# Which engine divides the attention outputs by their softmax denominators

## The edit

The multiplication of a group's output with its reciprocal denominators, 128 partitions by 512 elements, is issued by VectorE at the step `norm` and no longer by GpSimd, with the same waits and the same place in the list of steps. Its semaphore is now `v_att`, and everybody who waited for `g_att` waits for that. Nothing else differs.

```diff
@@ tensor_program, late()
                     elif c == 31:
-                        t.wait_ge(g_att, NG - 3 + k)
+                        t.wait_ge(v_att, NG - 3 + k)
@@ vector_program
+        def normalize(gi):
+            h, qc = gi // 4, gi % 4
+            v.wait_ge(a_rcp, gi + 1)
+            v.wait_ge(a_pv, gi + 1)
+            if h == NH - 1:
+                v.wait_ge(t_proj, N_PROJ)
+                dst = rows(qc, h)
+            else:
+                dst = ATTN[gi % 2][:]
+                if gi >= 2:
+                    v.wait_ge(l_att[gi % 2], 16 * (gi // 2))
+            v.tensor_tensor(dst, PVS[gi % 2][:], RDB[gi % 2][:], op=ALU.mult).then_inc(v_att, 1)
@@ vector_program, the walk over the steps
             elif x[0] == "acc":
                 accumulate(x[1])
+            elif x[0] == "norm":
+                normalize(x[1])
             elif x[0] == "abs":
                 absolute(x[1], x[2])
@@ scalar_program, output() and reciprocal()
             if gi >= 2:
-                s.wait_ge(g_att, gi - 1)
+                s.wait_ge(v_att, gi - 1)
@@ sync_program, the store of ATTN
-                    y.wait_ge(g_att, gi + 1)
+                    y.wait_ge(v_att, gi + 1)
@@ gpsimd_program
-        def normalize(gi):
...
-            g.tensor_tensor(dst, PVS[gi % 2][:], RDB[gi % 2][:], op=ALU.mult).then_inc(g_att, 1)
...
-            elif x[0] == "norm":
-                normalize(x[1])
```

More of the change, by code:

```diff
@@ L232, in build_nc @@
     t_pv, a_pv = sem("t_pv"), sem("a_pv")
-    v_sum, v_acc, v_accb, g_att = sem("v_sum"), sem("v_acc"), sem("v_accb"), sem("g_att")
+    v_sum, v_acc, v_accb, v_att = sem("v_sum"), sem("v_acc"), sem("v_accb"), sem("v_att")
     v_abs, a_sgn, v_cs = sem("v_abs"), sem("a_sgn"), sem("v_cs")
@@ L607, in vector_program @@
         v.wait_ge(v_cs, 2)
-        v.wait_ge(g_att, NG)
+        v.wait_ge(v_att, NG)
         for j in range(2):
@@ L905, in sync_program @@
                     attention_output(1, q)
-        y.wait_ge(g_att, NG)
+        y.wait_ge(v_att, NG)
         y.wait_ge(a_ring, N_RING)
```

## What the kernel has to compute

```python
x = L0_attn_x                                        # (8, 2048, 4096), float32
q, k, v = x @ wq.T, x @ wk.T, x @ wv.T               # 32, 8, 8 heads of 128; rotary embedding on q and k
scores = jnp.einsum('bhqd,bhkd->bhqk', q, k) / math.sqrt(HD)
scores = jnp.where(causal, scores, jnp.finfo(scores.dtype).min)
probs = jax.nn.softmax(scores, axis=-1)
out = jnp.einsum('bhqk,bhkd->bhqd', probs, v)        # then (B, S, H) @ wo.T
x = _layernorm(x + out @ wo.T)
row_scale = jnp.clip(jnp.mean(jnp.abs(weight), axis=1), 1e-08, None)
f = jnp.einsum('bsi,oi->bso', x, jnp.sign(weight / row_scale[:, None])) * row_scale * scale_param
x = _layernorm(x + jnp.nan_to_num(f))
```

## The kernel as it stood

| | |
|---|---|
| median of 3 runs | 3861.13 us (3848.64 to 3864.44) |
| profiled execution, its time | 3855.35 us |
| its span on the slowest core | 3853.8 us (cores: 3838.6 to 3853.8) |
| granted TensorE clock, mean of a core | 0.982 to 0.984 |
| busy share of the span: TensorE, VectorE, ScalarE, GpSimd | 96%, 63%, 31%, 17% |
| chain that ended last: TensorE, DMA, VectorE, issue, ScalarE | 83%, 6%, 5%, 3%, 1% |

### One profiled run, no edit

How to read it: one execution, slowest core, us unless ns; L and a number is a source line. 1 busy time by engine, 2 the same in 40 slices (tenths; PEclk the granted TensorE clock), 3 DMA queues, 4 the chain that set the end, 5 groups by cost and what they waited for, 6 DMA issues and landing times.

```text
span 3853.8 us, 59949 instructions; the slowest of 8 cores (3838.6 to 3853.8 us)
## 1 busy us (share of the span) xinstructions
PE 3680.7 (96%) x18340; PEld 1787.0 (46%) x18340; DVE 2445.5 (63%) x3600; ACT 1198.7 (31%) x1859; POOL 670.8 (17%) x1070
## 2 busy tenths in 40 slices
PE   4899999999999999999979999999999999999896
PEld 1344444444444444444434444444444444444785
DVE  0377887878878788786873333345445656577876
ACT  0045445554454545545550000111111111100110
POOL 4012221221222212221220000111111111111120
PEclk8899999999999999999999999999999999999998
DMA  9744544444443534443274444588996667588875
GB/s 150 118 86 81 99 80 88 82 90 91 89 91 70 96 74 89 79 80 72 56 228 159 153 152 153 175 229 239 235 222 171 200 196 205 157 261 257 251 228 167
DMA packets 198632, 558.67 MB, mean 145 GB/s; under 512 B 25136, under 2 KB 52272, under 8 KB 183088
## 3 DMA queue, kind: packets, MB, share of 16 engines
q0 software_dynamic: 65952, 251.73, 30.2%
q1 hardware_dynamic: 132368, 303.11, 28.3%
HBM read 538.53 MB, written 184.03 MB: 187 GB/s over the span
## 4 chain that ended last, share of the span: by engine, by line
PE 83%; DMA 6%; DVE 5%; issue 3%; ACT 1%; SPq 1%; another core or an unknown queue 1%; POOL 0%; DVEq 0%; ACTq 0%; POOLq 0%
PE pj L387 31%; PE sr L484 25%; PE pj L484 12%; PE sr L413 6%; PE pv L431 5%; DMA out<-ny 3%; DMA xtb<-xt 1%; PE sr L376 1%; SPq L850 1%; DVE tf L623 1%; PE pj L376 1%; DVE yfb L694 1%; DMA xl<-yf_scr 1%; PE sr L440 1%
## 5 line engine op out<-in xcount | busy, mean ns | idle before, releaser
L387 PE MATMUL pj<-xtb,ws 128*128 128x512 bf16 x5760 | 1347.6, 380 | 3.6 <-DVE qt L551 3.4
L387 PEld LDWEIGHTS pj<-xtb,ws 128*128 128x128 bf16 x5760 | 559.7, 98 | 651.6 <-issue 12.3
L484 PE MATMUL sr<-xtb,sgb 128*128 128x512 bf16 (+1 forms) x3456 | 605.1, 337 | 5.9 <-DMA sgb<-sgn_scr 5.7
L484 PE MATMUL sr<-xtb,ws 128*128 128x512 bf16 x2688 | 585.2, 380 | 0.0
L753 ACT ACTIVATE pb<-sr 128x1024 bf16<-128x1024 f32 x384 | 389.2, 1020 | 292.3 <-PE sr L413 161.6
L484 PEld LDWEIGHTS sr<-xtb,sgb 128*128 128x128 fp8e4 x3456 | 339.5, 98 | 269.2 <-issue 10.3
L573 DVE TENSOR_TENSOR acc<-acc,pb 128x512 f32<-128x512 f32 (+1 forms) x512 | 337.5, 659 | 118.7 <-ACT pb L753 56.5
L484 PEld LDWEIGHTS sr<-xtb,ws 128*128 128x128 bf16 x2688 | 263.4, 98 | 318.9 <-issue 3.0
L413 PE MATMUL sr<-qt,kt 128*128 128x512 bf16 (+3 forms) x1280 | 340.6, 348 | 24.0 <-ACT pb L750 10.8
L810 ACT ACTIVATE sq<-xa 128x512 f32<-128x512 f32 x192 | 121.3, 632 | 774.2 <-DVE xa L640 515.4
L576 DVE TENSOR_TENSOR acc<-acc,pb 128x512 f32<-128x512 f32 (+2 forms) x544 | 313.3, 576 | 59.1 <-DVE acc L573 3.2
(11 more groups left out here) (103 smaller groups left out, 3015.0 us busy)
## 6 DMA issues: line engine op xcount, KB each, us to landing
ws<-wo_scr SPq DMA_DIRECT2D x64, 1024.0 KB, 6.4
sgb<-sgn_scr SPq DMA_DIRECT2D x128, 512.0 KB, 6.2
wf<-wf_s POOLq DMA_DIRECT2D x64, 512.0 KB, 5.5
wo_scr<-wo_s POOLq DMA_DIRECT2D x32, 1024.0 KB, 15.7
xn<-xt SPq DMA_DIRECT2D x128, 256.0 KB, 5.6
xa_scr<-xa POOLq DMA_DIRECT2D x128, 256.0 KB, 6.1
xl<-xa_scr SPq DMA_DIRECT2D x128, 256.0 KB, 6.8
y_scr<-ny POOLq DMA_DIRECT2D x128, 256.0 KB, 6.8
```

What stands on the lines that cost most here:

```text
L387: mm = t.matmul(proj_bank(tile), WS[n % 2][:, c * 128:(c + 1) * 128], rows(ch, c), start=(c == 0), stop=(c == IC - 1))
L484: mm = t.matmul(LATE_BANKS[u % 6][:, 0:width(u)], strip(n)[:, c * 128:(c + 1) * 128], rows(k, c, stage), start=(c == 0), stop=(c == IC - 1))
```

## Forecast, written ahead of the run

TensorE was taken to bound the stage, with VectorE's slack deciding the cost: 4 to 8 us more TensorE idle, less a microsecond or two from GpSimd, entered as 3861 + 4 = 3865 us, range 3850 to 3885.

## Timing with the edit

Change in run time: +0.32%.

| | before | changed |
|---|---|---|
| median | 3852.83 us (23 runs) | 3868.11 us (23 runs) |
| ratio, with its 95% interval | | 1.0032 (1.0016 to 1.0048) |
| profiled execution: its time, its span | 3855.35 us, 3853.8 us | 3866.61 us, 3865.1 us |
| VectorE busy, GpSimd busy | 2445.5 us, 670.8 us | 2472.8 us, 495.9 us |

The kernel became slower by 0.32%, about 12 us. The medians are over all 23 runs; the ratio leaves out the runs in which one half of the chip was clearly throttled. The predicted 3865 us is close to the 3868.11 us measured, and its range holds the result.

The account below looks back on a forecast made before the run.

Parts of the forecast that it names:

- TensorE bounds the stage, and VectorE's slack decides: Projections and attention, 200 to 1900 us: only VectorE work exceeding the slack of two score buffers reaches TensorE.
- Two-input operation of that shape, 0.69 us, 88 us in all: Moved multiplications: VectorE needs 688 ns each, so gains about 81 us from 200 to 1900 us, 88 us for 128 groups.
- a microsecond or two: Relieved GpSimd: selections may come a little earlier, giving a microsecond or two back in the sum.
- On nobody's direct path: Moved multiplication: its result is stored to DRAM and its buffers are reused two groups later, so nobody waits directly.
- The wait for the reciprocal is cheap: VectorE's wait at the multiplication: cheap, as ScalarE makes the reciprocal before the next exponential, which VectorE's next sum needs anyway.
- TensorE's idle time grows by a quarter through late exponentials: Ahead of the scores, 200 to 1900 us: TensorE's 22.3 us idle grows by a quarter; with the last head, 4 to 8 us.
- The last head, where the prediction expected a cost: Dense last head: some added TensorE idle time, counted within the 4 to 8 us in all.

Follow-up runs that it names:

- second comparison: The changed kernel unaltered, run again beside the kernel before: ratio 1.0020 (1.0009 to 1.0031), at full clock 3846.4 us, 5.5 us above the kernel before.

## Afterwards

### Why the kernel became 0.3% slower, and what the prediction had right and wrong

**The main cause.** Two delays of 3.5 to 4 us reach TensorE, and a small gain stands against them. TensorE makes the same 18340 weight loads in the same order in both kernels; the times below are means over eight cores between the same two loads, and the places are named by their time in the kernel before.

The larger is at the end of attention, about 4 us. The multiplication now stands behind other work in VectorE's list and finishes later: on average 3.0 us after the reciprocal and the copy are ready (core 4 of the changed kernel, 128 groups) where it was 1.7 to 1.8 us on GpSimd (two cores, of two traces), though the operation itself is shorter (0.69 us for 1.27 us). SyncE sends the loads for the output projection behind one of these results. They start 16.4 us ahead of the last projection matmul instead of 19.9 us on most cores of the kernel before. TensorE waits there in any case, for the ninth of ten such loads, and the eighth lands 61 to 67 us after the first is sent in either kernel. The wait is 15.3 and 15.6 us in the mean of the cores in two traces of the changed kernel, 11.5 and 8.6 us in two traces of the kernel before. Part of that only takes the place of earlier waits: the stretch from 2000 to 2030 us, which holds it, takes 30.2 us in both traces of the changed kernel, 27.6 and 25.0 us before, so 4 us, give or take one.

The other is in attention itself: from 300 to 1900 us the changed kernel needs 1604.3 and 1604.0 us, the kernel before 1600.6 and 1600.3 us. At four places, where VectorE reduces weights just ahead, the added 0.69 us makes the sums, the exponentials and then TensorE late: it waits 2.96 us instead of 2.36 us, and at one place more than before its granted clock falls to the lower level behind the wait. Between core 5 of the kernel before and core 4 of the changed one, that drop is 1.7 us of 4.2 us. The gain is 1.5 us between 1900 and 2000 us, at the last head; with GpSimd relieved of all but one column and the work not given to VectorE it was the same 1.5 us. Together that is 3.5 + 4 - 1.5, about 6 us; the spans of cores at full clock say 5.5 us.

Two runs tell the place from the work. With the multiplication cut to one column, the kernel was 3.3 us faster than before when GpSimd kept it and 3.1 us slower when VectorE had it. The traces of these two runs are alike in attention (1600.9 us both) and differ at the hand-over to the output projection (26.4 and 30.3 us, for 30.2 us in the changed kernel). So the delay at the hand-over comes from the place in VectorE's list, and the one in attention from the 0.69 us of work. That the late block of loads is what lengthens the wait is read from the traces; moving the loads ahead of that store was not tried.

**The size.** On cores that kept their clock (a mean granted clock of at least 0.9815) the changed kernel is 5.5 us longer (3846.4 against 3840.8 us). The ratios, 1.0032 and 1.0020, hold more than this. In the first pair of traces the slowest core had a granted clock of 0.84 from 3700 to 3800 us, where the programs are the same and the kernel before had 0.97; 6.6 us of the 11.3 us between these two cores arose after 3700 us. In a second comparison such losses of clock were as frequent before (6% of cores) as after (5%). That the change does not cause them is inferred from this.

That 3865 us came so close to the 3868.11 us measured is in part luck. The forecast was 4 us on top of 3861 us, the median of three runs; over 23 runs that median is 3852.83 us, and the rise was 12 us by the ratio.

**"TensorE bounds the stage, and VectorE's slack decides."** Right. VectorE took 88 us, and the attention stretch from 300 to 1900 us became only 3.5 us longer. The slack ends close behind: with every multiplication done twice that stretch took 1615.2 us and the kernel 13 us more than the changed one, and done four times it took about 220 us more than before.

**"Two-input operation of that shape, 0.69 us, 88 us in all."** Right for the operation (688 ns) and wrong for VectorE's load. Its busy time rose by 27.3 us only, 2445.5 to 2472.8 us. GpSimd's multiplication had been holding up VectorE's operations that ran beside it. The mean of the first sum of two exponential blocks fell from 829 to 690 ns and that of the cast from 520 to 427 ns. The prediction counted nothing for a relieved GpSimd in its argument and "a microsecond or two" in its sum; freeing GpSimd alone gave 3.3 us, of which the traces place 1.5 us, at the last head.

**"On nobody's direct path."** This is the step that failed. It was argued from the steady state, where the result goes to DRAM and the buffers come back two groups later. For the last heads the store is followed in the same queue by loads that TensorE will wait for, and the sum had no term for the 4 us that this costs.

**"The wait for the reciprocal is cheap."** Right as said: VectorE stood 5.8 us at it in all. But only one side of the meeting was looked at. VectorE hardly waits for the reciprocal, yet the reciprocal waits for VectorE, 2.4 us on average until the multiplication begins (core 4), because rotary work stands ahead of it and itself waits for TensorE.

**"TensorE's idle time grows by a quarter through late exponentials."** Right in kind, and too high in the size that it was given. Late exponentials do reach TensorE, at the four places behind a weight reduction, and cost attention 3.5 us, nearly half of it by the clock, which the prediction did not count. Sums of waits do not show it: ScalarE's wait for VectorE's sums was 108.5 us before and 102.8 us after. The last head, where the prediction expected a cost, gave 1.5 us back. Measured against the run in which GpSimd multiplied one column only, the terms of the prediction, 4 to 8 us for VectorE less 1 to 2 us for GpSimd, were about 9 us and 3 us. The net, +4 us against a measured 5.5 us at full clock, came near by luck: the missing hand-over and the overrated attention nearly cancelled.

### What to carry to other kernels

Before moving a small operation to a faster engine, read where it would stand in that engine's order and what the engine waits for just ahead of it; the shorter duration can be lost several times over in the queue. Then follow its result to every queue that waits for it in order, and look at the transitions between stages as well as at the steady state. When an effect is a few tenths of a per cent, compare the cores that kept their clock and not only the slowest core of each run; and compare two traces between the same instructions. Here that showed 3.5 us that the time from first to last projection matmul (1801.3 and 1800.4 us) had hidden.

### What the runs showed of the hardware

An operation of VectorE can be stretched by one of GpSimd that runs beside it. The kernel before, core 0:

```profile
1973.09 1.27 POOL L985 TENSOR_TENSOR attn<-pvs,rdb 128x512 bf16<-128x512 f32 x1 [4.35 <-ACT rdb L768]
1973.12 1.52 DVE L581 CAST accb<-acc 128x512 bf16<-128x512 f32 x1 [0.17 <-DVE acc L576]
```

The same cast in the changed kernel, core 4, at the same point:

```profile
1977.93 0.43 DVE L581 CAST accb<-acc 128x512 bf16<-128x512 f32 x1 [0.17 <-DVE acc L576]
```

The cast starts 0.03 us after GpSimd's multiplication and ends 0.28 us after it, having taken 1.52 us for 0.43. VectorE's rotary operations, which all have an operand in PSUM, show nothing of the kind: the first of them took 693 ns in the mean with GpSimd's multiplications and without. The Trainium skill, in "SBUF — State Buffer", section "Who interferes with whom", says that VectorE and GpSimd share one pair of ports by an exclusive lock, which a VectorE instruction with two SBUF inputs, or a cast in a two-port mode, contends for. The rows above agree: the two-input sums went from 829 to 690 ns and the cast from 520 to 427 ns once GpSimd no longer multiplied. That this cast runs in a two-port mode is not shown by any run here.

Longer waits of TensorE went with a lower clock. At the four places behind a weight reduction TensorE waited 2.36 us in the kernel before, and its granted clock then fell to the lower of its two levels (1.2 GHz) at three of the four, on 16 of 16 cores; with the waits of 2.96 us of the changed kernel (less at the first place of two cores) it did so at all four, on 16 of 16 cores. One such drop cost about 1.7 us.
